# Language-model tower on one core: the opening's gathers, warm-up, first deviations and first gates rearranged, the last tile stored by halves

## The chip, the cores and the metric

One NeuronCore of a Trainium2 chip runs the kernel once per launch. The metric is device time in microseconds (us); lower is better. The profile is of one execution, and its stretches are counted from the start of that execution's span.

## What is computed

The input is 2 x 1024 token numbers. For each of the 2048 tokens the program computes a row of 512 numbers:

```python
h = where(x < 8000, tok_emb[x], codebook[x - 8000] @ proj_w.T)     # 8000 x 512, 4096 x 64
n = layernorm(h)
gates = n @ W_in.T                                                  # 1024 gate channels
a = exp(-8 * sigmoid(gates[512:]) * softplus(a_param))
b = sqrt(1 - a**2) * sigmoid(gates[:512]) * n
h = h + scan(s[t] = a[t] * s[t-1] + b[t])                           # along each sequence
n = layernorm(h)
w = top2(softmax(n @ G))                                            # 8 experts
h = h + sum_e w_e * ((silu(n @ gate_e) * (n @ up_e)) @ down_e + (n @ A_e) @ B_e)
```

## The kernel before, in words

The tokens are handled in four blocks of 512 (`NB`), each of four tiles of 128 tokens (`TT`). A block's rows stand in the SBUF tensor `hidden` (three blocks fit). All large products are split: each operand is stored as a rounded part (`_hi`, written by ScalarE as a copy to fp32r) and a remainder (`_lo`, written by VectorE as a subtraction), and `split_product` (L262 to L265) issues three matmuls: hi by hi, hi by the data's lo, and the weight's lo by hi. So before a product can run, ScalarE and then VectorE must have handled both the weights and the data.

There is no scheduler. Each engine's program is one list written out by hand, and semaphores tie the lists together. What the change touches is the opening (block 0, and the loading of weights beside it), one place on GpSimd's list in the middle, and the last tile.

**The opening.** SyncE's queue loads the token numbers and the gate weights `w_in` in four pieces of 512 KB, the last two only when the text rows of block 0 have landed (L239 to L243), then the expert weights in eight pieces (`ffn_stage`, L199 to L202 and L245 to L253). VectorE turns the numbers into two index tables (L1124 to L1137). GpSimd (POOL) gathers by them, one indirect DMA per tile: a `codebook` row into `latents` and a `tok_emb` row into `hidden` (L1401 to L1408). For block 0 this is done by halves of two tiles: latents, text, latents, text, each half with its own semaphore. Rows that a gather skips must be zero, so VectorE and GpSimd clear the buffers first. VectorE also works out the softplus of `a_param` in 13 tiny steps, with ScalarE's Exp and Ln in between, and then writes `proj_lo`.

TensorE turns the latents (L281), projects them (L291, L292), and VectorE adds the result to `hidden` and takes mean and variance (`embed`: L925, L931, L934). GpSimd makes the inverse deviation from the variance with an addition and a power -0.5 (`inverse_std`, L1428 to L1435). VectorE normalises (`norm_1`, L950, two alternating buffers `normed`), TensorE turns the result (L298), ScalarE writes `x_hi` (L653) and VectorE `x_lo` (L957, called `low_1`). Then come the gates: eight channel groups `m`, for block 0 the groups 0 to 3 by halves of 256 tokens (`gate_group`), the rest by 512. `low_win(m)` (L1113) writes the lower part of group m's weights. Between its pieces of work in the opening TensorE runs transposes of the identity into a bank that nobody reads (`keep_warm`, L267 to L269): 14, 12 and 4.

**The middle.** GpSimd's list (L1442 to L1487) holds, for block 2: clear the rows, gather four tiles of text, then the inverse deviations of block 0's second normalisation (`inverse_std_2(0)`), then gather the latents of block 3. `norm_2(0, ...)` and `turn_2(0, ...)` wait for that deviation.

**The end.** For each tile TensorE sums 15 matmuls of 512 columns (`down_part`), VectorE adds the bank to the rows (`finish`, L1108), and SyncE's queue stores the tile, 256 KB (L257).

## Time and profile before

| | before |
|---|---|
| time, median of 3 runs (lowest to highest) | 316.9 us (316.78 to 317.34) |
| the profiled execution's own time | 317.46 us |
| its span, first to last instruction | 315.7 us |
| TensorE busy | 300.3 us, 95% of the span |
| VectorE, ScalarE, GpSimd busy | 219.6, 137.5, 66.0 us |
| mean granted TensorE clock | 0.995 of full |
| TensorE busy in 0 to 8, 8 to 16, 16 to 20 us | 3.25, 5.26, 2.14 us |
| TensorE busy in 20 to 52 us | 31.7 of 32 us |
| TensorE busy in 52 to 100 us | 46.3 of 48 us |
| TensorE busy in 100 to 300 us | 199.2 of 200 us |
| TensorE busy in 300 to 315.7 us | 12.4 of 15.7 us |

PE is TensorE's matmuls, DVE is VectorE, ACT ScalarE, POOL GpSimd, SP SyncE's queue. A row of the timeline gives start, duration, engine, line, operation, output and input, and in brackets how long the engine had stood idle before it and whom it waited for. Starts of neighbouring rows may overlap by some hundredths, since ends are modelled. Device time is the span and about 1.8 us around it.

### The profile page before, as it was taken

Reading aid. Unit: us, or ns where it says so; the run is one execution under the profiler, and the core shown is the slowest. Engines: PE = TensorE matmul, PEld = TensorE weight load, DVE = VectorE, ACT = ScalarE, POOL = GpSimd, SP = SyncE. Lnnn points to the kernel's source line nnn. Section 1 sums busy time; section 2 is a strip of 40 time slices with the busy share of each in tenths; the row PEclk is TensorE's granted clock in tenths of the full one; section 3 lists DMA queues with packets and bytes.
Section 4 is the critical chain, followed back from the end, with each engine's and each line's share of the span. In section 5 each row is a group of like instructions: output and inputs, shape, how many; then the busy total and the mean of one; then the engine's idle time right before and its main releaser. Section 6 shows DMA issues by size and latency. Waiting matters only on the chain.

```text
span 315.7 us, 4012 instructions
## 1 busy us (share of the span) xinstructions
PE 300.3 (95%) x1494; PEld 250.5 (79%) x1494; DVE 219.6 (70%) x448; ACT 137.5 (44%) x220; POOL 66.0 (21%) x70
## 2 busy tenths in 40 slices
PE   4679999989999999999999999999999999999996
PEld 3569988768887788888888888888888888888874
DVE  4786889969879858661999838641769887346521
ACT  4365799947644313344393303234592302113200
POOL 6878075287020000370020000100000011000000
PEclk9979999999999999999999999999999999999999
DMA  6434710051000002020000001100000002000011
GB/s 187 127 100 138 257 68 6 0 147 44 1 2 1 0 0 102 33 86 2 0 1 2 1 0 66 69 0 0 2 0 0 2 1 100 2 33 0 0 64 71
DMA packets 6739, 13.54 MB, mean 43 GB/s; under 512 B 1754, under 2 KB 2089, under 8 KB 6720
## 3 DMA queue, kind: packets, MB, share of 16 engines
q1 hardware_dynamic: 4496, 10.05, 9.4%
q0 software_dynamic: 1792, 2.91, 3.4%
q10 hardware_dynamic: 432, 0.33, 0.3%
q8 instruction: 12, 0.20, 0.3%
q14 instruction: 7, 0.06, 0.1%
HBM read 10.90 MB, written 4.19 MB: 48 GB/s over the span
## 4 chain that ended last, share of the span: by engine, by line
PE 77%; POOL 7%; issue 7%; DVE 5%; DMA 1%; ACT 1%; POOLq 0%; DVEq 0%
PE ring L263 16%; PE ring L265 16%; PE ring L264 16%; PE rows L263 6%; PE rows L265 6%; PE rows L264 6%; PE turn L298 4%; POOL hidden L1407 2%; PE turn L378 2%; POOL latents L1407 2%; PE ring L370 1%; PE ring L327 1%; PE rows L292 1%; PE rows L291 1%; DMA latents<-codebook,image_idx 1%
## 5 line engine op out<-in xcount | busy, mean ns | idle before, releaser
L263 PE MATMUL ring<-x_hi,ffn_hi 128*128 128x512 f32 x144 | 57.0, 396 | 0.5 <-DVE prod L1096 0.2
L265 PE MATMUL ring<-x_hi,ffn_lo 128*128 128x512 f32 x144 | 56.3, 391 | 0.0
L264 PE MATMUL ring<-x_lo,ffn_hi 128*128 128x512 f32 x144 | 56.1, 390 | 0.0
L1430 POOL TENSOR_SCALAR rstd<-moments 128x4 f32<-128x4 f32 (+1 forms) x10 | 4.9, 491 | 174.6 <-DVE moments L934 174.5
L263 PE MATMUL ring<-xg_hi,win_hi 128*128 128x512 f32 (+1 forms) x108 | 41.0, 380 | 0.1
L264 PE MATMUL ring<-xg_lo,win_hi 128*128 128x512 f32 (+1 forms) x108 | 39.6, 367 | 0.0
L265 PE MATMUL ring<-xg_hi,win_lo 128*128 128x512 f32 (+1 forms) x108 | 39.6, 367 | 0.0
L722 ACT ACTIVATE xg_hi<-prod 128x512 fp32r<-128x512 f32 x20 | 12.6, 630 | 48.2 <-DVE prod L1096 48.2
L263 PEld LDWEIGHTS ring<-x_hi,ffn_hi 128*128 128x128 f32 x144 | 27.1, 188 | 6.7 <-DVE prod L1096 0.7
L263 PE MATMUL rows<-ffn_hi,xg_hi 128*128 128x512 f32 x80 | 31.9, 399 | 0.1
L265 PEld LDWEIGHTS ring<-x_hi,ffn_lo 128*128 128x128 f32 x144 | 27.0, 188 | 5.8
L264 PEld LDWEIGHTS ring<-x_lo,ffn_hi 128*128 128x128 f32 x144 | 27.1, 188 | 5.5
L265 PE MATMUL rows<-ffn_hi,xg_lo 128*128 128x512 f32 x80 | 31.2, 390 | 0.0
L264 PE MATMUL rows<-ffn_lo,xg_hi 128*128 128x512 f32 x80 | 31.2, 390 | 0.0
L1108 DVE TENSOR_TENSOR hidden<-hidden,rows 128x512 f32<-128x512 f32 x16 | 11.0, 687 | 18.8 <-PE rows L265 18.8
L950 DVE TENSOR_SCALAR normed<-hidden,moments,rstd 128x512 f32<-128x512 f32 x32 | 18.4, 606 | 8.2 <-POOL rstd L1433 8.2
L263 PEld LDWEIGHTS ring<-xg_hi,win_hi 128*128 128x128 f32 x108 | 20.4, 188 | 3.7 <-DVE xg_lo L957 0.7
L265 PEld LDWEIGHTS ring<-xg_hi,win_lo 128*128 128x128 f32 x108 | 20.3, 188 | 3.5
L264 PEld LDWEIGHTS ring<-xg_lo,win_hi 128*128 128x128 f32 x108 | 20.4, 189 | 2.9
L1407 POOL DMA_INDIRECT latents<-codebook,image_idx x16 | 20.9, 1307 | 5.5 <-issue 4.2
L1006 DVE TENSOR_TENSOR_SCAN chan<-decay,carry,chan 128x512 f32<-128x512 f32 x16 | 20.6, 1285 | 0.6
L931 DVE BATCH_NORM_STATS2 stats<-hidden 128x6 f32<-128x512 f32 x32 | 20.5, 681 | 0.0
(160 smaller groups left out, 579.0 us busy)
## 6 DMA issues: line engine op xcount, KB each, us to landing
out<-hidden SPq DMA_DIRECT2D x16, 256.0 KB, 2.0
decay<-w_in SPq DMA_DIRECT2D x2, 512.0 KB, 5.0
x_full<-w_in SPq DMA_DIRECT2D x2, 512.0 KB, 3.9
x_full<-w_ffn SPq DMA_DIRECT2D x2, 512.0 KB, 3.8
hidden<-w_ffn SPq DMA_DIRECT2D x2, 512.0 KB, 4.5
prod<-w_ffn SPq DMA_DIRECT2D x2, 512.0 KB, 4.6
prod<-w_ffn SPq DMA_DIRECT2D x2, 256.0 KB, 4.3
chan<-proj ACTq DMA_DIRECT2D x1, 256.0 KB
```

The lines of the kernel that those rows point to most:

```text
L263: pe.matmul(acc, w_hi, x_hi, start=first, stop=False)
L264: pe.matmul(acc, w_hi, x_lo, start=False, stop=False)
L265: return pe.matmul(acc, w_lo, x_hi, start=False, stop=last)
L298: mm = pe.transpose(bank[:, c * P:(c + 1) * P], normed[:, j % 2, c * P:(c + 1) * P], ident[:, :])
L378: mm = pe.matmul(turn[0][:, :], router_w[:, k * 2 * E:k * 2 * E + P], x[:, k, :], start=(x is x2_hi and k == 0), stop=(x is x2_lo and k == ...
L722: act.activation(xg_hi[:, c, :], prod[:, c % 3, :], ACT.Copy)\
L931: dve.bn_stats(stats[:, t, :], row(b, t)).then_inc(done, 1)
L950: dve.tensor_scalar(normed[:, j % 2, :], row(b, j), moments[:, j, 0:1], rstd[:, j, :], ALU.subtract, ALU.mult)\
L1006: dve.tensor_tensor_scan(chan[:, c, :], decay[:, c, :], chan[:, c, :], initial=carry[:, c, :], op0=ALU.mult, op1=ALU.add)\
L1108: dve.tensor_tensor(row(b, j), row(b, j), rows[j % 2][:, :], ALU.add)\
L1407: pool.indirect_dma_start(out=dst(j), out_offset=None, in_=table, in_offset=bass.IndirectOffsetOnAxis(ap=idx[:, t:t + 1], axis=0), bounds_ ...
L1430: pool.tensor_scalar(rstd[:, first:last, :], moments[:, first:last, 1:2], EPS, None, ALU.add).then_inc(done, 1)
```

## The change

1. **A trial gather.** The first thing on GpSimd's list, after four small memsets, is a gather of 128 times row 0 of the codebook into the buffer `normed` (semaphore `trial_in`). VectorE waits for it just before `norm_1(0, 0)`, which overwrites that buffer. The large memset of block 1's rows leaves GpSimd's list; VectorE clears them in two parts (`cleared`). `select` is cleared between two gathers.
2. **Products of zeros ahead of the work.** `keep_warm` issues fp32r matmuls of 128 columns of the cleared `router_w` by itself in place of transposes: 44 from the moment `router_w` is clear (not waiting for the identity), then 20, and no third group.
3. **First deviations by ScalarE.** For block 0's first normalisation ScalarE takes the square root of variance plus epsilon (`deviation`), VectorE the reciprocal (`invert`). The square root's table is loaded by a dummy before `proj_hi`. GpSimd no longer computes these two.
4. **Upper parts first.** Group 0 of block 0, and of the later blocks, runs its eight matmuls with `x_hi` first and waits for `x_lo` only before the last four (`gate_group_early`).
5. **Order and queues.** `a_param` is loaded on SyncE's queue ahead of `w_in` instead of on ScalarE's ahead of `proj`. `low_win` 2 to 5 each stand later in VectorE's list. The first piece of the expert weights goes to free rows of `hidden` and waits for nothing; the next two go to `x_full`; so `full_1(1, ...)` waits for one more `low_ffn`.
6. **The middle.** Text of block 2 is gathered two tiles, then `inverse_std_2(0)`, then two tiles.
7. **The end.** The last tile's product runs as two halves of 256 columns in two banks (`last_down`), each added and stored by itself.

GpSimd's list at the start of the program, before (DMA is a gather; the numbers are elements per partition; L1430 is the first inverse deviation):

```order
L1442 MEMSET latents 128x512
L1443 MEMSET quarter 128x1
L1444 MEMSET minus_half 128x4
L1445 MEMSET router_w 128x192
L1446 MEMSET hidden 128x2048
L1407 DMA latents<-codebook,image_idx 128x64 x2
L1407 DMA hidden<-tok_emb,text_idx 128x512 x2
L1407 DMA latents<-codebook,image_idx 128x64 x2
L1407 DMA hidden<-tok_emb,text_idx 128x512 x2
L1455 MEMSET select 128x640
L1430 ISA
L1430 TENSOR_SCALAR rstd<-moments 128x2
```

and now:

```order
L1515 MEMSET router_w 128x192
L1516 MEMSET ap_sb 128x1
L1517 MEMSET quarter 128x1
L1520 DMA normed<-codebook,route 128x64
L1524 MEMSET latents 128x512
L1525 MEMSET minus_half 128x4
L1479 DMA latents<-codebook,image_idx 128x64 x2
L1479 DMA hidden<-tok_emb,text_idx 128x512 x2
L1479 DMA latents<-codebook,image_idx 128x64 x2
L1532 MEMSET select 128x640
L1479 DMA hidden<-tok_emb,text_idx 128x512 x2
L1479 DMA latents<-codebook,image_idx 128x64 x4
```

The trial and the memset of `latents` now stand between the small memsets and the first real gather, and no deviation stands between block 0's gathers and block 1's.

VectorE's list from the statistics of block 0's first half to the `x_lo` of the second, before:

```order
L1180 CAST latent_parts<-latents 128x2x64
L1182 TENSOR_TENSOR latent_parts<-latents,latent_parts 128x2x64
L1113 TENSOR_TENSOR win_lo<-decay,win_hi 128x512
L950 TENSOR_SCALAR normed<-hidden,moments,rstd 128x512 x2
L1113 TENSOR_TENSOR win_lo<-decay,win_hi 128x512
L957 TENSOR_TENSOR x_lo<-turn,x_hi 128x4x128 x2
L925 TENSOR_TENSOR hidden<-hidden,rows 128x512 x2
L931 BN_STATS stats<-hidden 128x6 x2
L934 BN_AGGR moments<-stats 128x2 x2
L1113 TENSOR_TENSOR win_lo<-x_full,win_hi 128x512 x2
L950 TENSOR_SCALAR normed<-hidden,moments,rstd 128x512 x2
L957 TENSOR_TENSOR x_lo<-rows,x_hi 128x4x128 x2
```

and now:

```order
L1244 TENSOR_TENSOR latent_parts<-latents,latent_parts 128x2x64
L1030 RECIPROCAL rstd<-route 128x2
L1006 TENSOR_SCALAR normed<-hidden,moments,rstd 128x512 x2
L1174 TENSOR_TENSOR win_lo<-decay,win_hi 128x512
L1013 TENSOR_TENSOR x_lo<-turn,x_hi 128x4x128 x2
L981 TENSOR_TENSOR hidden<-hidden,rows 128x512 x2
L987 BN_STATS stats<-hidden 128x6 x2
L990 BN_AGGR moments<-stats 128x2 x2
L1174 TENSOR_TENSOR win_lo<-decay,win_hi 128x512
L1030 RECIPROCAL rstd<-route 128x2
L1006 TENSOR_SCALAR normed<-hidden,moments,rstd 128x512 x2
L1174 TENSOR_TENSOR win_lo<-x_full,win_hi 128x512
```

One `win_lo` has left the stretch before the first `normed`, and one fewer stands between the first and the second pair.

The diff, cut to its core:

```diff
         @block.sync
             sp.dma_start(ids_sb[:, :], ids).then_inc(ids_in, 16)
+            sp.dma_start(ap_sb[:, 0:1], a_param).then_inc(a_in, 16)
...
             for n in range(NP):
-                if n < 2:
-                    sp.wait_ge(win_lo_ready, 2 * n + 6)
-                if n == 2:
+                if n in (1, 2):
+                    sp.wait_ge(win_lo_ready, 2 * n + 4)
+                if n == 3:
                     sp.wait_ge(text_in, ROWS_IN)
...
+            sp.wait_ge(finished, TT * NB)
+            sp.dma_start(out[TT * NB - 1, :, 0:D // 2], row(NB - 1, TT - 1)[:, 0:D // 2])\
+                .then_inc(stored, 16)
+            sp.wait_ge(finished, TT * NB + 1)
+            sp.dma_start(out[TT * NB - 1, :, D // 2:D], row(NB - 1, TT - 1)[:, D // 2:D])\
+                .then_inc(stored, 16)
...
         @block.tensor
             def keep_warm(n):
                 for _ in range(n):
-                    pe.transpose(ring[3][:, 0:P], ident[:, :], ident[:, :])
+                    pe.matmul(ring[3][:, 0:P], router_w[:, 0:P], router_w[:, 0:P],
+                              start=True, stop=True)
...
+            def gate_group_early(b, h, first_half):
+                x_hi, x_lo = x1_buffers(b)
+                at = halves(h)
+                pe.wait_ge(x1_hi_ready, TT * b + 2 * (h + 1))
+                for k in range(KC):
+                    pe.matmul(ring[0][:, at], win_hi[:, 0, k, :], x_hi[:, k, at],
+                              start=k == 0, stop=False)
+                    pe.matmul(ring[0][:, at], win_lo[:, 0, k, :], x_hi[:, k, at],
+                              start=False, stop=False)
+                pe.wait_ge(x1_lo_ready, TT * b + 2 * (h + 1))
+                for k in range(KC):
+                    mm = pe.matmul(ring[0][:, at], win_hi[:, 0, k, :], x_lo[:, k, at],
+                                   start=False, stop=k == KC - 1)
...
-            keep_warm(14)
+            keep_warm(44)
+            pe.wait_ge(ident_in, 16)
             turn_latents_0(0)
             project(0, 0)
-            keep_warm(12)
+            keep_warm(20)
             turn_latents_0(1)
             turn_1(0, 0)
             turn_1(0, 1)
             project(0, 2)
-            keep_warm(4)
-            pe.wait_ge(x1_lo_ready, 2)
-            for m in range(3):
+            gate_weights(0)
+            gate_group_early(0, 0, True)
+            for m in (1, 2):
...
         @block.scalar
+            def deviation(h):
+                half = slice(2 * h, 2 * h + 2)
+                act.wait_ge(stats1_done, 4 * (h + 1))
+                act.activation(std[:, half, :], moments1[:, half, 1:2], ACT.Sqrt,
+                               bias=eps[:, 0:1]).then_inc(rooted, 1)
...
+            act.wait_ge(pool_set, 4)
+            act.activation(ap_sb[:, 12:13], quarter[:, :], ACT.Sqrt)
             act.activation(proj_hi[:, :], proj_raw, ACT.Copy).then_inc(proj_hi_ready, 1)
...
         @block.vector
+            dve.memset(hidden[:, TT:TT + TT // 2, :], 0.0).then_inc(cleared, 1)
             dve.wait_ge(ids_in, 16)
...
             low_win(1)
+            dve.memset(hidden[:, TT + TT // 2:2 * TT, :], 0.0).then_inc(cleared, 1)
             embed(0, 0)
             split_first(0, 2, 4, (latents_in_0[1], ROWS_IN // 2), 2)
-            low_win(2)
+            invert(0)
+            dve.wait_ge(trial_in, 16)
             norm_1(0, 0)
...
         @block.gpsimd
+            pool.indirect_dma_start(
+                out=normed[:, 0, 0:Q], out_offset=None, in_=codebook,
+                in_offset=bass.IndirectOffsetOnAxis(ap=first_row[:, 0:1], axis=0),
+                bounds_check=VQ - 1, oob_is_err=False).then_inc(trial_in, 16)
...
-            inverse_std(0, moments1, rstd1, stats1_done, rstd1_ready, 0, 0, 2)
             gather_latents(1)
-            inverse_std(0, moments1, rstd1, stats1_done, rstd1_ready, 2, 2, 4)
...
-            gather_text(2)
+            gather_text(2, tiles=(0, 1))
             inverse_std_2(0)
+            gather_text(2, tiles=(2, 3))
             gather_latents(3)
```

## Rows read from the trace of the kernel before

**Rows 1.** Page, part 1: busy time, share of the span, instructions

```profile
PE 300.3 (95%) x1494; PEld 250.5 (79%) x1494; DVE 219.6 (70%) x448; ACT 137.5 (44%) x220; POOL 66.0 (21%) x70
```

**Rows 2.** Windows; then each engine's busy us, granted clock, DMA share, GB/s

```profile
20.00:22.00 2.00, 2.00 (x8) 1.60 (x8) 2.00 (x4) 2.00 (x5) 1.55 (x2) 0.50 0.41 155
...
150.00:250.00 100.00, 100.00 (x485) 83.53 (x484) 72.07 (x150) 45.04 (x72) 2.97 (x4) 1.00 0.03 11
```

**Rows 3.** Timeline of POOL, first 18 us

```profile
4.51 1.27 POOL L1407 DMA_INDIRECT latents<-codebook,image_idx  x1 [1.26 <-DVE text_idx L1136]
...
9.98 1.52 POOL L1407 DMA_INDIRECT latents<-codebook,image_idx  x1 [0.30 <-issue]
11.81 1.00 POOL L1407 DMA_INDIRECT latents<-codebook,image_idx  x1 [0.30 <-issue]
...
14.41 1.00 POOL L1407 DMA_INDIRECT hidden<-tok_emb,text_idx  x1 [0.30 <-issue]
...
16.44 1.22 POOL L1433 TENSOR_TENSOR rstd<-rstd,minus_half 128x2 f32<-128x2 f32 x1
```

**Rows 4.** Timeline of DVE, first 30 us

```profile
3.34 0.17 DVE L1133 TENSOR_TENSOR image_idx<-image_idx,route 128x16 int32<-128x16 int32 x1
...
5.59 0.15 DVE L1144 TENSOR_SCALAR ap_sb<-ap_sb 128x1 f32<-128x1 f32 x1 [1.99 <-DMA ap_sb<-a_param]
...
8.70 0.71 DVE L1172 TENSOR_TENSOR proj_lo<-chan,proj_hi 128x512 fp32r<-128x512 f32 x1
...
12.65 0.69 DVE L925 TENSOR_TENSOR hidden<-hidden,rows 128x512 f32<-128x512 f32 x1 [1.41 <-PE rows L292]
...
15.29 0.30 DVE L934 BATCH_NORM_AGGREGATE moments<-stats 128x2 f32<-128x6 f32 x2
...
15.88 0.26 DVE L1180 CAST latent_parts<-latents 128x128 fp32r<-128x128 f32 x1 [0.29 <-DMA latents<-codebook,image_idx]
...
17.69 1.00 DVE L950 TENSOR_SCALAR normed<-hidden,moments,rstd 128x512 f32<-128x512 f32 x2 [0.63 <-POOL rstd L1433]
...
25.31 1.01 DVE L950 TENSOR_SCALAR normed<-hidden,moments,rstd 128x512 f32<-128x512 f32 x2 [0.62 <-POOL rstd L1433]
...
27.77 1.29 DVE L957 TENSOR_TENSOR x_lo<-rows,x_hi 128x512 fp32r<-128x512 f32 x2 [1.45 <-ACT x_hi L653]
```

**Rows 5.** Timeline of ACT, first 21 us

```profile
6.19 1.28 ACT L788 ACT_TABLE_LOAD   x1
...
18.99 1.17 ACT L653 ACTIVATE x_hi<-turn 128x512 fp32r<-128x512 f32 x2 [1.61 <-PE turn L298]
```

**Rows 6.** Timeline of PE, first 30 us

```profile
10.09 0.69 PE L281 MATMUL ring<-ident,latent_parts 128*128 128x128 f32 x2 [3.95 <-DVE latent_parts L1182]
...
26.50 1.03 PE L298 MATMUL rows<-ident,normed 128*128 128x128 f32 x8
...
29.11 0.39 PE L263 MATMUL ring<-x_hi,win_hi 128*128 128x256 f32 x1
```

**Rows 7.** Chain of waits: start, us, what; two gate matmuls of 256 columns

```profile
22.30 0.21 PE ring L264
...
24.02 0.12 PE ring L265
```

**Rows 8.** Timeline around 60 to 72 us, three engines

```profile
63.29 1.04 POOL L1407 DMA_INDIRECT hidden<-tok_emb,text_idx  x1 [0.79 <-POOL hidden L1469]
...
70.56 1.00 DVE L950 TENSOR_SCALAR normed<-hidden,moments,rstd 128x512 f32<-128x512 f32 x2 [3.03 <-POOL rstd L1433]
...
71.16 1.18 PE L298 MATMUL turn<-ident,normed 128*128 128x128 f32 x8 [1.13 <-DVE normed L950]
```

**Rows 9.** The last sum; DMA issues: count, KB each, median us to landing

```profile
312.54 0.69 DVE L1108 TENSOR_TENSOR hidden<-hidden,rows 128x512 f32<-128x512 f32 x1 [2.71 <-PE rows L265]
...
out<-hidden SPq DMA_DIRECT2D x16, 256.0 KB, 2.0
...
hidden<-tok_emb,text_idx POOLq DMA_INDIRECT x16, 3.3
```

More of the change, by code:

```diff
@@ L185, in tower_program @@
         rstd1_ready = sem("rstd1_ready")
+        rooted = sem("rooted")
+        inverted = sem("inverted")
+        trial_in = sem("trial_in")
         rstd2_ready = sem("rstd2_ready")
@@ L486, in down_part, with last_down @@
                     mm.then_inc(down_done, 1)
+            def last_down(h):
+                b, j = NB - 1, TT - 1
+                cols = slice(h * D // 2, (h + 1) * D // 2)
+                bank = (rows[1], turn[0])[h]
+                for n, c in enumerate(ORDER):
+                    at = DN + c * D
+                    dn = slice(at + cols.start, at + cols.stop)
+                    mm = split_product(bank[:, cols], xg_hi[:, c, j * P:(j + 1) * P],
+                                       xg_lo[:, c, j * P:(j + 1) * P],
+                                       ffn_hi[:, dn], ffn_lo[:, dn], n == 0, n == GC - 1)
+                mm.then_inc(down_done, 1)
             def first_downs(b):
@@ L557, in _ @@
             gate_group(0, 3, halves(0), True)
-            pe.wait_ge(x1_lo_ready, 4)
-            gate_group(0, 0, halves(1))
+            gate_group_early(0, 1, False)
             pe.wait_ge(x1_full, 2)
@@ L795, in _ @@
             high_win(3)
+            deviation(0)
             copy_latents_0(1)
@@ L810, in _ @@
                 .then_inc(router_hi_ready, 1)
+            deviation(1)
             act.activation(ap_sb[:, 12:13], ap_sb[:, 0:1], ACT.Tanh)
@@ L969, in norm_1, with invert @@
                 normalise(b, j, moments1, rstd1, normed1)
+            def invert(h):
+                half = slice(2 * h, 2 * h + 2)
+                dve.wait_ge(rooted, h + 1)
+                dve.reciprocal(rstd1[:, half, :], std[:, half, :]).then_inc(inverted, 1)
             def low_1(b, j):
@@ L1155, in _ @@
             dve.tensor_tensor(col(6), col(6), col(7), ALU.add).then_inc(soft_dve, 1)
+            dve.memset(hidden[:, TT // 2:TT, :], 0.0).then_inc(zeroed, 1)
             dve.wait_ge(soft_act, 2)
@@ L1197, in _ @@
             embed(0, 2)
-            low_win(4)
-            low_win(5)
+            low_win(3)
+            invert(1)
             norm_1(0, 2)
             norm_1(0, 3)
+            low_win(4)
             low_1(0, 2)
             low_1(0, 3)
+            low_win(5)
             split_first(1, 0, TT, (latents_in, ROWS_IN), 4)
@@ L1396, in _ @@
             low_prod(3, 3)
-            for j in range(TT):
+            for j in range(TT - 1):
                 finish(3, j)
+            for h in range(2):
+                cols = slice(h * D // 2, (h + 1) * D // 2)
+                dve.wait_ge(down_done, TT * NB + h)
+                dve.tensor_tensor(row(3, TT - 1)[:, cols], row(3, TT - 1)[:, cols],
+                                  (rows[1], turn[0])[h][:, cols], ALU.add).then_inc(finished, 1)
         @block.gpsimd
@@ L1451, in _ @@
                 gather_latents(0, latents_in_0[h], half)
+                if h:
+                    pool.memset(select[:, :, :].bitcast(F32), 0.0).then_inc(pool_set, 1)
                 pool.wait_ge(zeroed, h + 1)
```

55 lines of the change are left out of this document (29 added, 26 removed).

## The prediction

> **What bounds the kernel now.** I read the page's busy times first: TensorE works 300.3 of 315.7 us [rows 1]. The windows then say where the other 15 us are: none between 150 and 250 us, where it is busy 100.00 of 100.00 us [rows 2]. Only time outside such stretches can be saved: the opening, one hole near 70 us, and what follows the last matmul. For the opening I followed the chain of waits through the timelines of the engines. It runs over GpSimd. The first gather starts at 4.51, although its index table was ready at 3.34 + 0.17 = 3.51; the last gather of block 0 ends at 14.41 + 1.00 = 15.41, and only behind it and a memset comes the inverse deviation, whose second step ends at 16.44 + 1.22 = 17.66 [rows 3], while the moments were there at 15.29 + 0.30 = 15.59 [rows 4]. VectorE normalises at 17.69. Second halves follow: `normed` at 25.31, waiting for GpSimd again, and `x_lo` until 27.77 + 1.29 = 29.06 [rows 4]. From 29.11 [rows 6] TensorE has work almost without a gap; so **what decides is how much earlier than 29.11 this point comes**, and whether the rest moves with it.
>
> **The first turn.** VectorE writes `proj_lo` at 8.70 to 9.41 [rows 4] and reaches the split of the first latents behind it; the turn is at 10.09 [rows 6]. `proj_lo` hangs on the softplus, and that on `a_param`, which lands at 5.59 [rows 4]. On the queue ahead of `w_in` I let it land with the token numbers, near 3.3. Exp and the steps to the logarithm's input are then done by 4.3, its table load takes 1.28 [rows 5], then comes a new load of the square root's table, 1.28 more, so `proj_hi` can start at 7.2, and `proj_lo` ends near 8.5: 0.9 us earlier. The added memset of 1024 columns ahead of the indices delays them by some 0.15.
>
> **The trial gather.** The gap from ready indices to the first gather is 4.51 - 3.51 = 1.00, and this gather takes 1.27, against 1.00 for the usual one [rows 3]. But at 63.29, long after the first gather, the gap behind a fulfilled wait is 0.79 as well [rows 8]: most of it seems to belong to every gather behind a wait, not to the first alone. So I take for the trial a gain of 0.2 in the gap and 0.27 in the duration, less the 0.15 of the indices: gathers 0.3 earlier. Its bounds: 0.8 earlier if the whole gap goes; 0.8 later if trial (1.00 + 1.27), memset of `latents` (0.5) and another gap of 1.0 stand in a row from 1.1, which would put the first real gather at 4.9, and its own start-up cost is not saved.
>
> **The first deviation.** Without GpSimd, it takes ScalarE's square root and VectorE's reciprocal, both tiny (I take 0.3 together). It now has cover: VectorE must first split the latents of half 1, and those landed at 15.88, 4.07 after their gather was issued at 11.81 [rows 3, 4]. So with gathers 0.3 earlier, and half of the 0.5 by which the gather at 9.98 was drawn out beside `low_win` (1.52 against 1.00), they land near 15.2. Split 0.55 and reciprocal 0.15 give `norm_1(0, 0)` at **16.0** instead of 17.69. The moments are no later: the first addition waited for TensorE at 12.65 [rows 4]; now it waits for the text of half 0, whose gather is issued near 8.35 and lands 3.3 later [rows 9], 11.65, so the moments are there at 14.6. Bounds of 16.0: 15.2 (moments plus deviation, latents no bound) and 16.8 (gathers 0.8 late).
> The Trainium skill (GPSIMD Engine Reference, Key points) says that GpSimd shares its SBUF interfaces with VectorE and suffers beside two-input instructions. The gather of 1.52 beside the two-input `low_win` agrees. As VectorE's list runs earlier but in the same order, by that rule this gather would stay at 1.52 and the sum lose 0.25.
>
> **From there to the second half.** Between the two pairs of `normed` lay 25.31 - 17.69 = 7.62 us. One `low_win` less (0.63, half of the pair that took 1.26 us there), no wait for GpSimd (0.62), a reciprocal more (0.15): 6.5. So `norm_1(0, 2)` at 22.5. TensorE must not be late there: both `x_hi` were ready 18.99 + 1.17 - 17.69 = 2.47 after the first `normed` [rows 5], so the upper parts start at 18.4, and the 36 half-width matmuls of groups 0 to 2 end at 18.4 + 36 x 0.12 = 22.8 [rows 7], just ahead of the turned second half. Before, it was TensorE that was late: it turned at 26.50 [rows 6] what had been ready from 25.86. From the first `normed` to the end of `x_lo` of a pair I take 3.2, as at 17.69 (to 20.9): 22.5 + 3.2 = 25.7, and group 0's second half starts on its upper parts as TensorE gets free, near **25.8**. **Gain of the opening: 29.11 - 25.8 = 3.3.** What follows needs things that move as well: block 1's gathers start right after block 0's (near 15 instead of 17.85) and its text some 5 us earlier, since the two deviations left GpSimd's list; expert weights are asked for earlier too. VectorE's and ScalarE's lists are the same from there on. I cost all this at nothing; if VectorE falls short, the lower `ffn` parts would be late next.
>
> **Clock.** From 20 to 22 us the granted clock was 0.50, the 1.2 GHz level [rows 2], and a gate matmul took 0.21 us; at 24.02 it took 0.12 [rows 7], the 2.4 GHz level. Before the rise TensorE had been working without pause since 19 us. The 22.8 above supposes 2.4 GHz from the start. Half-speed all the way would be 36 x 0.213 = 7.7 us and end at 26.1. If the rise comes 2.5 us into the groups, 1.25 us are lost, of which about 0.5 are covered, since the data of half 1 aren't turned before 24.
> The Trainium skill (TensorE: Matmul & The Clock Gate, Part 4) says that transposes don't count as activity for the clock gate. By this rule products do what the old warm-up could not; no row here tells the two apart. Its Part 1 lets the level fall again in a long pause; TensorE still pauses between the groups of products, and that is rival A.
>
> **The hole near 70.** TensorE stood 1.13 us for `normed`, VectorE 3.03 for the deviation, because GpSimd first issued four gathers from 63.29 [rows 8]. With two gathers (2.6 us) moved behind it the deviation is ready before TensorE gets there. The moved gathers have cover: their rows are added 8 us later. **Gain 1.1**, between 0 and 1.3.
>
> **Last tile.** 30 matmuls of 256 columns at 0.12 are 3.6 against 15 at 0.227, 3.4: +0.2. The addition behind the last matmul has half the width: 0.69 [rows 9] becomes 0.4, -0.3. The store has half the size; of 2.0 us to landing [rows 9] most should stay, -0.1. Net **-0.2**, between -0.5 and +0.2.
>
> **Sum.** 3.3 + 1.1 + 0.2 = 4.6. The profiled execution took 317.46 (span 315.7), so 312.9; the median of the runs, 316.9, lies 0.56 below it. I forecast the median: 316.9 - 4.6 = **312.3 us**.
>
> **Rivals.**
> A, *the clock or the latents give part of it back*: TensorE pauses between the 44 products and the first turn, and again before the latents of half 1, and enters the gates at 1.2 GHz; or the gathers are no earlier. For: it fell back to 0.50 after such pauses before [rows 2]. Against: more real products. With 0.75 us lost by the clock and 0.5 by the gathers the gain is 3.4: 313.5.
> B, *the hole stays*: once TensorE is earlier, it waits at 70 for another thing, VectorE's list (split lower weights) or the second normalisation. Against: VectorE idled 3.03 us there [rows 8]. Gain 3.5: 313.4.
> C, *more*: the trial takes the whole 1.00 us gap, `norm_1(0, 0)` comes at 15.2 and small waits of TensorE further on vanish: gain 6.0, 310.9.
> D, *slower, the trial's landing*: VectorE's wait for `trial_in` stands before `norm_1(0, 0)`; all of its list, and with it TensorE's, queues behind. 128 reads of one and the same row could serialise. It decides once the landing passes 16.0; each us then costs one, and past 20.6 the kernel is slower. At 22 it gives 318.3. Against: gathers of distinct rows landed in 3 to 4 us, and the trial is issued near 2.
> E, *the rearrangement does nothing of what it says*: TensorE at half speed through all three groups, ending at 26.1, when it turned at 26.50 before; only hole and tail are left: gain 1.7, 315.2.
>
> **How the numbers follow.** The forecast has 0.50, A 0.22, B 0.08, C 0.12, E 0.06, D 0.02. The forecast's own bounds (opening 2.5 to 4.1, hole, tail) give 311.3 to 313.4; the range reaches out to C and past A, **310.4 to 314.3**; outside are D, E and the edges of A and C, under 0.2. About 0.2% (0.6 us) is what a measurement can tell from no change. Every case but D gains more: faster 0.97, same 0.01, slower 0.02.
>
> **What would show it.** First gather near 4.2 (4.51); `norm_1(0, 0)` near 16.0 (17.69), waiting for latents, not for GpSimd; `norm_1(0, 2)` near 22.5; gate matmuls of 256 columns at 0.12 us from the first one on; first matmul of group 0's second half near 25.8; no wait of TensorE at its first turn of block 0's second normalisation; the last addition 0.4 us. It would be wrong if VectorE stood before `norm_1(0, 0)` for the trial, if the gates began at 0.21 us, or if a new wait of TensorE appeared between 26 and 100 us.

## The result and the profile after

| | before | changed |
|---|---|---|
| median (lowest to highest) | 317.12 us (316.78 to 317.68) | 313.84 us (313.64 to 314.55) |
| runs | 4 | 4 |
| profiled execution, its span | 317.46, 315.7 us | 313.94, 312.1 us |

The ratio is 0.9908, interval 0.989 to 0.9925: by the medians the kernel gained 3.3 us of the 4.6 forecast (by the ratio, 2.9). The median lies in the range, 1.5 us above the forecast.

From here on the line numbers are those of the changed kernel. First the page, part 1, of the changed kernel, against [rows 1]:

```profile
PE 306.1 (98%) x1543; PEld 259.5 (83%) x1543; DVE 221.2 (71%) x453; ACT 139.5 (45%) x224; POOL 62.3 (20%) x68
```

TensorE is busy 5.8 us longer in a shorter span: the 64 filling products are 14 us of it, where 30 transposes stood before. The timeline of PE in the opening (in brackets, the idle time before a row and whom the engine waited for):

```profile
1.06 9.65 PE L284 MATMUL ring<-router_w 128*128 128x128 f32 x44 [1.06 <-POOL quarter L1517]
10.51 0.65 PE L297 MATMUL ring<-ident,latent_parts 128*128 128x128 f32 x2
...
12.28 0.63 PE L308 MATMUL rows<-proj_lo,latent_T 128*128 128x512 f32 x1
12.71 0.63 PE L307 MATMUL rows<-proj_hi,latent_T 128*128 128x512 f32 x1
...
13.56 4.36 PE L284 MATMUL ring<-router_w 128*128 128x128 f32 x20
17.72 0.65 PE L297 MATMUL ring<-ident,latent_parts 128*128 128x128 f32 x2
18.16 1.91 PE L314 MATMUL turn<-ident,normed 128*128 128x128 f32 x8
19.73 0.78 PE L307 MATMUL rows<-proj_hi,latent_T 128*128 128x512 f32 x1
...
21.12 0.40 PE L308 MATMUL rows<-proj_lo,latent_T 128*128 128x512 f32 x1
21.36 0.28 PE L362 MATMUL ring<-x_hi,win_hi 128*128 128x256 f32 x1
21.47 0.28 PE L364 MATMUL ring<-x_hi,win_lo 128*128 128x256 f32 x1
...
25.66 1.03 PE L314 MATMUL rows<-ident,normed 128*128 128x128 f32 x8
...
27.98 0.28 PE L362 MATMUL ring<-x_hi,win_hi 128*128 128x256 f32 x1
```

Read the pace, from start to start. The 44 products took 9.65 us, 0.215 us each for 128 columns. What level that is shows in the projections right behind them, at 12.28 and 12.71: 0.43 us for 512 columns, where 512 columns take 0.227 us at 2.4 GHz. The eight turns at 18.16 took 1.57 us until the next row, about 0.2 each. The gates at 21.36 follow each other at 0.12 us for 256 columns, the 2.4 GHz pace. So the level rose only near 21.0, among the projections, 20 us after the products began; behind both groups of products the work ran at the pace of 1.2 GHz.

The kernel before was not at 1.2 GHz all this time. TensorE's timeline before (its own line numbers; the 12 transposes, then the second turn of the latents, the turns of `normed`, and a projection):

```profile
13.18 2.73 PE L269 MATMUL ring<-ident 128*128 128x128 f32 x12
16.52 0.44 PE L281 MATMUL ring<-ident,latent_parts 128*128 128x128 f32 x2 [0.61 <-DVE latent_parts L1182]
18.30 1.23 PE L298 MATMUL turn<-ident,normed 128*128 128x128 f32 x8 [1.34 <-DVE normed L950]
19.17 0.78 PE L291 MATMUL rows<-proj_hi,latent_T 128*128 128x512 f32 x1
```

There the latents' turn took 0.44 us where the change's took 0.65, and the eight turns 0.87 us until the next row, 0.11 each. So the level had risen by 16.5, behind four projections and the 12 transposes. TensorE then stood idle for 0.61 and 1.34 us, and the level fell back near 19.2 (granted clock 0.58 from 19 to 20 us, 0.50 from 20 to 22 [rows 2]) until near 22.6. In the change the same four projections and 20 products stand in that place, and no rise came behind them.

The other thing to see is that neither turn of the latents has a wait in brackets: the data was ready and TensorE was not. VectorE's timeline says since when:

```profile
4.37 0.15 DVE L1206 TENSOR_SCALAR ap_sb<-ap_sb 128x1 f32<-128x1 f32 x1 [0.52 <-DMA ap_sb<-a_param]
...
9.51 0.29 DVE L1244 TENSOR_TENSOR latent_parts<-latents,latent_parts 128x128 fp32r<-128x128 f32 x1
...
15.88 0.19 DVE L1242 CAST latent_parts<-latents 128x128 fp32r<-128x128 f32 x1
...
16.61 1.06 DVE L1006 TENSOR_SCALAR normed<-hidden,moments,rstd 128x512 f32<-128x512 f32 x2
...
24.73 1.00 DVE L1006 TENSOR_SCALAR normed<-hidden,moments,rstd 128x512 f32<-128x512 f32 x2
```

The first split ended at 9.80 and its turn started at 10.51; the second ended near 16.4 and its turn started at 17.72, 1.3 us late, behind the 20 products. `normed` moved from 17.69 [rows 4] to 16.61 and now stands behind no wait for GpSimd. Of these 1.08 us TensorE left 0.14 at the turn of `normed`, which starts at 18.16 for 18.30.

The gathers, from GpSimd's timeline:

```profile
1.75 1.27 POOL L1520 DMA_INDIRECT normed<-codebook,route  x1 [0.67 <-issue]
...
4.54 1.00 POOL L1479 DMA_INDIRECT latents<-codebook,image_idx  x1 [0.94 <-DVE text_idx L1198]
5.85 1.00 POOL L1479 DMA_INDIRECT latents<-codebook,image_idx  x1 [0.30 <-issue]
...
9.76 1.52 POOL L1479 DMA_INDIRECT latents<-codebook,image_idx  x1 [0.30 <-issue]
```

Against [rows 3] the first gather starts no earlier (4.54 for 4.51), its 1.27 us has become 1.00, and the rest is 0.2 us earlier. VectorE never waited for the trial.

The hole near 70 us, timeline of three engines, against [rows 8]:

```profile
64.92 1.11 POOL L1502 TENSOR_SCALAR rstd<-moments 128x4 f32<-128x4 f32 x1 [0.28 <-DVE moments L990]
...
67.50 1.00 DVE L1006 TENSOR_SCALAR normed<-hidden,moments,rstd 128x512 f32<-128x512 f32 x2 [0.95 <-POOL rstd L1505]
...
68.85 1.03 PE L314 MATMUL turn<-ident,normed 128*128 128x128 f32 x8
```

The wait of 1.13 us is gone: `normed` is ready before TensorE gets there. In its place one other wait grew. The longest in the list of TensorE's waits from 30 us on (us in total, times, longest) is now:

```profile
PE turn L343 <- DVE chan L1067: 0.9, 1, 0.9
```

This wait, at 58.36 us, was 0.55 us before, at 59.35. VectorE's list (four scans of block 0) sets it, so of the 1.13 us that group 0's second half came earlier (27.98 for 29.11 [rows 6]) 0.99 arrived there.

**Where the 3.6 us of span went.** 0.99 from the opening; 1.32 more at the turn near 70 (71.16 - 68.85 = 2.31 in all); about 0.8 more in small steps until the last tile; and at the end 0.66 us less from the last addition to the end of the span (315.7 - 312.54 = 3.16, now 312.1 - 309.60 = 2.50), of which about 0.2 goes back into the narrower matmuls. The last addition, VectorE's timeline:

```profile
309.60 0.42 DVE L1469 TENSOR_TENSOR hidden<-hidden,turn 128x256 f32<-128x256 f32 x1 [1.38 <-PE turn L279]
```

So hole, tail and later steps gave some 2.6 us where 1.3 was forecast, and the opening 1.0 to 1.1 where 3.3 was. The experiments are mostly about the opening.

### The profile page after: what moved, and what is told of

It reads as the page before. It is cut to its first block, busy times and chain, and to the rows that moved or that the text cites. A ratio compares the mean times of both kernels' runs of the same rounds, so it can differ in the third digit from the quotient of the medians.

```text
span 312.1 us, 4121 instructions
## 1 busy us (share of the span) xinstructions
PE 306.1 (98%) x1543; PEld 259.5 (83%) x1543; DVE 221.2 (71%) x453; ACT 139.5 (45%) x224; POOL 62.3 (20%) x68
## 4 chain that ended last, share of the span: by engine, by line
PE 92%; DVE 5%; ACT 1%; issue 1%; POOL 0%; DVEq 0%; POOLq 0%
PE ring L277 17%; PE ring L279 17%; PE ring L278 17%; PE rows L277 6%; PE rows L279 6%; PE rows L278 6%; PE ring L284 4%; PE turn L314 4%; PE turn L409 2%; DVE chan L1067 2%; PE rows L307 2%; PE rows L308 1%; PE ring L401 1%; PE ring L343 1%; DVE chan L1062 1%; PE ring L368 1%
## 5 line engine op out<-in xcount | busy, mean ns | idle before, releaser
L277 PE MATMUL ring<-xg_hi,win_hi 128*128 128x512 f32 x84 | 33.6, 400 | 0.0
L278 PE MATMUL ring<-xg_lo,win_hi 128*128 128x512 f32 x84 | 32.8, 391 | 0.0
L279 PE MATMUL ring<-xg_hi,win_lo 128*128 128x512 f32 x84 | 32.8, 390 | 0.0
L277 PE MATMUL rows<-ffn_hi,xg_hi 128*128 128x512 f32 (+1 forms) x80 | 31.4, 392 | 0.1
L279 PE MATMUL rows<-ffn_hi,xg_lo 128*128 128x512 f32 (+1 forms) x80 | 30.7, 384 | 0.0
L278 PE MATMUL rows<-ffn_lo,xg_hi 128*128 128x512 f32 (+1 forms) x80 | 30.7, 383 | 0.0
L1479 POOL DMA_INDIRECT latents<-codebook,image_idx x16 | 19.7, 1230 | 5.4 <-issue 4.5
L1479 POOL DMA_INDIRECT hidden<-tok_emb,text_idx x16 | 18.2, 1138 | 5.6 <-issue 4.0
L1013 DVE TENSOR_TENSOR x_lo<-turn,x_hi 128x512 fp32r<-128x512 f32 x18 | 11.9, 687 | 10.4 <-ACT x_hi L698 10.4
L739 ACT ACTIVATE decay<-ring 128x512 f32<-128x512 f32 x16 | 9.5, 596 | 21.0 <-PE ring L279 21.0
```

The source lines that it names most:

```text
L277: pe.matmul(acc, w_hi, x_hi, start=first, stop=False)
L278: pe.matmul(acc, w_hi, x_lo, start=False, stop=False)
L279: return pe.matmul(acc, w_lo, x_hi, start=False, stop=last)
L1013: dve.tensor_tensor(x_lo[:, 0:KC, tok], bank[:, :].rearrange("p (c t) -> p c t", c=KC), x_hi[:, 0:KC, tok].bitcast(F32), ALU.subtract)\
L1479: pool.indirect_dma_start(out=dst(j), out_offset=None, in_=table, in_offset=bass.IndirectOffsetOnAxis(ap=idx[:, t:t + 1], axis=0), bounds_ ...
```

## Experiments

Each kernel is compared with runs of the kernel before from the same batch: median 317.31 us for fewer products, none, ones, and 22 and 10 wide ones; 317.03 for 29 and 18 wide ones, no trial, the middle and the whole tile; 317.13 for the other four. Each ratio is to that. The change itself ran in a batch of its own (317.12), so differences from it between batches are given by medians and by ratios where the two disagree.

### Fewer products, and none

```diff
-            keep_warm(44)
+            keep_warm(38)
...
-            keep_warm(20)
+            keep_warm(12)
```

> 38 and 12 products of zeros in place of 44 and 20; nothing else. Theory 'in the way': at 0.215 us each (44 took 9.45 us, 20 took 4.3 us) the products hold TensorE beyond the moment at which the data is there. Then the first turn comes at 9.85 (10.51), the second at 16.5 (17.72), group 0's second half near 26.8 (27.98), and the time falls by about 1.2 us, to 312.6. Rival 'needed for the clock': with fewer products the rise to 2.4 GHz, seen near 20.8, comes later, the first gate matmuls take 0.21 us, and the time is 313.8 or more.

The second kernel leaves both calls out.

> No products of zeros at all. 'In the way', with products that do nothing for the clock: the data-bound times of the run with 38 and 12 (first turn 9.85, second 16.5), the rise some 3 us after the real work begins at 16.5, and 312.6 us. 'Needed for the clock': a later rise, near 22 to 23, the first 12 to 24 gate matmuls at 0.21 us, 1 to 2 us lost against the run with 38 and 12.

With 38 and 12: 313.32 us (312.94 to 313.64), ratio 0.9864 (0.9838 to 0.989). With none: 313.81 us (312.77 to 314.02), ratio 0.9875 (0.9843 to 0.9907). TensorE's timeline without products:

```profile
9.93 0.66 PE L297 MATMUL ring<-ident,latent_parts 128*128 128x128 f32 x2 [9.93 <-DVE latent_parts L1242]
...
16.17 0.69 PE L297 MATMUL ring<-ident,latent_parts 128*128 128x128 f32 x2 [2.97 <-DVE latent_parts L1242]
...
20.38 0.41 PE L362 MATMUL ring<-x_hi,win_hi 128*128 128x256 f32 x1
20.59 0.41 PE L364 MATMUL ring<-x_hi,win_lo 128*128 128x256 f32 x1
```

Now TensorE waits for the data and both turns come earlier, by 0.6 and 1.55 us, as one theory had it. But the eight upper matmuls of group 0 run at 0.21 us; the level rises near 22.2, and group 0's second half starts at 27.8, only 0.2 us earlier than with the products. With 38 and 12 it is much the same: turns at 9.99 and 15.96, gates at 0.21 us from 20.21, a rise near 22.2, the second half at 27.73, and a gain of 0.5 us in the median where 1.2 was expected. Both theories held in part, and cancel: the 64 products delay the data and bring the rise little forward. In time they are worth nothing by the medians (313.84 with, 313.81 without); by the ratios the kernel without them is 1.0 us ahead, but the intervals touch.

### Ones instead of zeros

```diff
+            dve.memset(route_w[:, :, :].bitcast(F32), 1.0).then_inc(warm_set, 1)
...
-                    pe.matmul(ring[3][:, 0:P], router_w[:, 0:P], router_w[:, 0:P],
+                    pe.matmul(ring[3][:, 0:P], route_w[:, 0, :], route_w[:, 0, :],
```

> The products multiply ones in place of zeros (a tensor that VectorE sets first, which delays its list by up to 0.5 us); same number, same 128 columns. If zeros are why nine microseconds of products left TensorE at 1.2 GHz: the pace changes inside the first group from 0.215 to about 0.1 us, the group ends before 9, the rise is there long before 20.8, and the time is about 312.5 to 313. If the value doesn't matter: 44 products in 9.5 us again, and 313.8 to 314.3 us.

314.06 us (to 315.06), ratio 0.9904 (0.9876 to 0.9932), as the change. The 44 products took 9.65 us again, and the level rose near 23.1 in the profiled execution, the slowest of the three. It isn't the zeros.

### Wide products, then wide ones without a pause

```diff
+            dve.memset(route_w[:, :, :].bitcast(F32), 0.0).then_inc(warm_set, 1)
...
-            keep_warm(44)
+            keep_warm(22)
...
-                    pe.matmul(ring[3][:, 0:P], router_w[:, 0:P], router_w[:, 0:P],
+                    pe.matmul(ring[3][:, :], route_w[:, 0, :], route_w[:, :, :],
...
-            keep_warm(20)
+            keep_warm(10)
```

> Products of zeros of 512 columns in place of 128, half as many (22 and 10), with the same added VectorE memset. If the narrow form (0.215 us for 128 columns, twice what a real matmul's 0.21 for 256 columns would give) is why the clock stayed low: the pace changes from 0.43 to 0.23 within the first group, which ends near 7 to 8, and the time is 312.5 to 313. If zeros are the reason: 22 products in 9.5 us, 10 in 4.3, rise near 20.8 again, 313.8 to 314.3 us.

312.39 us (312.1 and 312.67), ratio 0.9838 (0.9804 to 0.9873). TensorE's timeline:

```profile
1.44 6.91 PE L285 MATMUL ring<-route_w 128*128 128x512 f32 x22 [1.44 <-DVE route_w L1185]
10.14 0.41 PE L298 MATMUL ring<-ident,latent_parts 128*128 128x128 f32 x2 [1.79 <-DVE latent_parts L1246]
...
19.08 0.36 PE L363 MATMUL ring<-x_hi,win_hi 128*128 128x256 f32 x1
19.27 0.28 PE L365 MATMUL ring<-x_hi,win_lo 128*128 128x256 f32 x1
```

At 0.43 us each throughout, 22 products would take 9.4 us; they took 6.91. The same group, in a window from 4.9 us on:

```profile
4.59 3.76 PE L285 MATMUL ring<-route_w 128*128 128x512 f32 x15
```

The first seven, from 1.44 to 4.59, came 0.45 us apart, these 15 about 0.24 apart: the rise came near 4.9. The gates run at 0.12 from the first one on. Zeros of 512 columns do what zeros, or ones, of 128 columns did not, though both kept the engine without a gap. After the pause of 1.79 us the level fell again; the windows of this kernel (granted clock is the third number from the end) show it:

```profile
12.00:13.00 1.00, 1.00 (x4) 0.81 (x3) 1.00 (x3) 0.01 (x1) 1.00 (x2) 0.50 0.39 64
...
15.00:16.00 1.00, 1.00 (x5) 0.64 (x3) 0.19 (x1) 0.17 (x1) 0.87 (x1) 0.93 0.55 154
```

With 29 and 18 products there is no pause before the first turn:

> The run with 512-column products of zeros, but 29 and 18 of them in place of 22 and 10, so that at 2.4 GHz they last until the data is there (1.44 to about 10.1, 12.1 to about 16.3). Theory 'TensorE's pauses let the level fall': with no pause it stays at 2.4 GHz from the first rise on, the windows from 11 to 15 us show 1.00 in place of 0.50; but the opening is then bound by the latents of half 1 (landed at 15.8), so the time stays within 0.3 us of 312.4. Rival: the fall at 11.8 came from something else; then the 18 run at 0.43 us each until a new rise, end after 18 and cost over 1 us: 313.5.

312.17 us (312.09 to 312.36), ratio 0.985 (0.9824 to 0.9876). The same window of this kernel:

```profile
12.00:13.00 1.00, 1.00 (x6) 0.81 (x5) 1.00 (x2) 0.37 (x1) 1.00 (x2) 1.00 0.25 49
```

The level holds at 1.00, and the pace agrees: the 18 products take 4.29 us, 0.23 each. Here the rise came near 6.6, though the products begin at 1.44 as they do with 22 and 10 (in a third such kernel, without upper parts first, near 7.6). Yet the gates start at 19.11, as without it, since in both kernels VectorE now waits for the latents of half 1:

```profile
15.82 0.26 DVE L1244 CAST latent_parts<-latents 128x128 fp32r<-128x128 f32 x1 [0.66 <-DMA latents<-codebook,image_idx]
...
16.58 1.00 DVE L1007 TENSOR_SCALAR normed<-hidden,moments,rstd 128x512 f32<-128x512 f32 x2
...
23.16 1.00 DVE L1007 TENSOR_SCALAR normed<-hidden,moments,rstd 128x512 f32<-128x512 f32 x2
```

### The kernel before with wide products

```diff
-                    pe.transpose(ring[3][:, 0:P], ident[:, :], ident[:, :])
+                    pe.matmul(ring[3][:, :], route_w[:, 0, :], route_w[:, :, :],
+                              start=True, stop=True)
...
-            keep_warm(14)
+            keep_warm(29)
...
-            keep_warm(12)
+            keep_warm(18)
...
-            keep_warm(4)
```

> The kernel before with 29, 18 and no products of zeros of 512 columns in place of 14, 12 and 4 transposes, and nothing else changed. If the clock decides: TensorE enters the gates at 2.4 GHz near 21 in place of at 1.2 GHz at 22.1, but the chain over GpSimd is untouched: norm_1(0, 0) still at 17.7, norm_1(0, 2) near 24.7, so 0.5 to 1.2 us faster than the kernel before, 315.8 to 316.6 in place of 317.0. If the clock alone would have given the whole gain of the opening (2.5 us): 314.5.

316.32 us (316.23 to 317.0), ratio 0.9978 (0.9967 to 0.999): 0.8 us, within what was expected if the clock decides. The first `normed` came earlier than expected, at 17.06 for 17.7: GpSimd's third latents gather took 1.00 us for 1.52 and its power step 0.77 for 1.22. So not all of the 0.8 us need be the clock's. The clock alone is worth little where the data is late: `normed` of the second half comes at 24.67, after 0.62 us for GpSimd's deviation, and TensorE waits 0.62 us for `x_lo` at 20.32. Clock and data pay together.

### The parts, one at a time

**Without the trial gather** (its `indirect_dma_start` and VectorE's wait for `trial_in` removed).

> The changed kernel without its trial gather and without VectorE's wait for it. 'The trial saves only the first gather's longer run': first gather at 4.4 to 4.55 and 1.27 us long, the later ones some 0.2 to 0.3 later than with the trial; as TensorE's products bound both turns anyway, the time is that of the changed kernel within 0.2 (313.8). Rival 'it saves code loading': first gather at 5 or later, everything behind it 0.5 to 1 us later and the time 314.3 or more.

314.88 us (314.1 to 315.11), ratio 0.9926 (0.9905 to 0.9948), which the change's interval touches: 1.0 us above the change by the medians, 0.6 by the ratios, where 0.2 was expected. GpSimd's timeline without the trial:

```profile
4.29 1.27 POOL L1478 DMA_INDIRECT latents<-codebook,image_idx  x1 [2.72 <-DVE text_idx L1198]
5.87 1.00 POOL L1478 DMA_INDIRECT latents<-codebook,image_idx  x1 [0.30 <-issue]
```

The second gather starts at 5.87, with the trial at 5.85. The indices are ready at 3.38 without the trial and at 3.84 with it, so the gap is 0.91 without and 0.70 with: the trial takes 0.21 from the gap and 0.27 from the duration, and the indices come 0.46 later. VectorE's timelines show why, first the kernel without it, then the change:

```profile
3.12 0.17 DVE L1195 TENSOR_TENSOR image_idx<-image_idx,route 128x16 int32<-128x16 int32 x1
```

```profile
3.12 0.52 DVE L1195 TENSOR_TENSOR image_idx<-image_idx,route 128x16 int32<-128x16 int32 x1
```

The step starts at the same time and takes 0.52 us for 0.17 (the one before it, 0.65 for 0.17). In the change GpSimd's memset of `latents` stands beside them, from 3.02 to 3.56, pushed there by the trial; without it, it is over at 1.53. What slows this profiled run is the clock: the level rose near 22.9 for 21.0, and group 0's second half came at 28.80 for 27.98, with the same starts up to 20.3. The moment of the rise varies with narrow products, in kernels whose opening is otherwise alike (21.0 in the change, 22.9 here, 22.6 and 21.8 in the next two), so time alone can't settle a part this small here; the trace can.

**The middle put back** (`gather_text(2)` whole ahead of `inverse_std_2(0)`).

> The changed kernel with all four text gathers of block 2 ahead of inverse_std_2(0) again. If the hole near 70 us is what the split closed: TensorE waits about 1.1 to 1.3 us for normed near 70, and the time is 1.1 to 1.3 above the changed kernel's, 315.0. If the hole had gone anyway with the earlier opening: 313.8.

315.54 us (315.15 to 316.1), ratio 0.9946 (0.9921 to 0.997): 1.2 (by the ratios) to 1.7 us (by the medians) slower than the change. Part of that is the later rise: TensorE is already 0.69 us behind the change at 58 us (59.05 for 58.36). At the turn near 70 it is 2.01 behind (70.86 for 68.85), so 1.32 belong to the middle. Its list of TensorE's waits has the old one again:

```profile
PE turn L314 <- DVE normed L1006: 1.2, 1, 1.2
```

**The last tile whole** (one product, one addition, one store).

> The changed kernel with the last tile summed, added and stored whole, as before. The traces give the halves 0.66 us behind the last matmul (3.16 before, 2.50 after, to the span's end) less 0.2 for 30 narrower matmuls: 0.4 to 0.5 slower than the changed kernel, 314.3. If the forecast of 0.2 was right: 314.0.

314.71 us (314.7 to 315.1), ratio 0.9932 (0.9906 to 0.9957): 0.8 to 0.9 slower in time, though the two intervals overlap. In the trace the last addition starts 3.1 us ahead of the span's end, for 2.50 with halves; less the 0.2 of matmuls that is 0.4. The other 0.4 is the opening: with its rise near 21.8 this kernel is 0.37 us behind the change at 58 us (58.73 for 58.36).

**First deviations back on GpSimd**, in the kernel with 29 and 18 wide products (`deviation`, `invert` and the square root's dummy out, `inverse_std` for both halves back on GpSimd's list).

> The run with 29 and 18 wide products, but the first deviations computed by GpSimd as before (two steps behind the gathers of block 0, and again behind the latents of block 1). If that is what bound the opening before: norm_1(0, 0) at 17.6 in place of 16.6, norm_1(0, 2) later as well, group 0's second half about 1.0 to 1.5 later, and 313.3 to 313.8 us against 312.2. If the deviation doesn't matter once TensorE is at 2.4 GHz: 312.2 to 312.5.

314.96 us (314.81 to 315.19), ratio 0.9928 (0.9909 to 0.9948): 2.5 to 2.8 us slower than its base, well over what either theory allowed. VectorE's timeline:

```profile
17.25 1.00 DVE L1003 TENSOR_SCALAR normed<-hidden,moments,rstd 128x512 f32<-128x512 f32 x2 [0.70 <-POOL rstd L1501]
...
24.58 1.00 DVE L1003 TENSOR_SCALAR normed<-hidden,moments,rstd 128x512 f32<-128x512 f32 x2 [0.93 <-POOL rstd L1501]
```

The second `normed` is 1.42 us later than in the base, and with TensorE at 2.4 GHz nothing covers that: it waits 0.81 and 0.94 us for the two. The lag against the base is 1.6 us at 28 us, 2.1 at the next normalisation's turn (44.70 for 42.64) and 2.3 at 58.85 (for 56.58); block 1's gathers stand behind these deviations, and its text is issued from 24.74 on for 21.02. In TensorE's list the wait at 58 us grew from 0.94 to 1.16 and one for VectorE's `prod` from 0.2 to 0.6; that the late gathers cause them is not shown.

**No upper parts first**, same base (all groups wait for `x_lo`, in the later blocks too).

> The run with 29 and 18 wide products, without upper parts first, in all blocks. In block 0 the gates then wait for x_lo, near 19.8 in place of 19.1, but TensorE is idle before the second pair's turn (23.75) for some 0.3 us, which takes up half. In the later blocks each first group waited some 0.3 us for x_lo before. Theory 'small but real, in the later blocks': 0.5 to 0.9 us slower, 312.7 to 313.1. Rival 'hidden': 312.2 to 312.4.

313.45 us (313.28 to 314.0), ratio 0.9882 (0.9861 to 0.9903): 1.0 to 1.3 us slower, above both theories. TensorE's timeline shows the wait that the upper parts cover (block 1's latents are turned at 28.49 for 27.84, so about half of it lies in the opening; some 0.1 us of that comes with this kernel's later rise, at `normed`'s turn, 17.32 for 17.18):

```profile
19.93 0.39 PE L278 MATMUL ring<-x_hi,win_hi 128*128 128x256 f32 x1 [0.64 <-DVE x_lo L1016]
```

### A version put together from these runs

On the base with wide products: no trial; `route_w` cleared first by GpSimd, so the products start earlier, 24 and 16 of them; block 1's first clearing behind the indices; `proj_hi` ahead of the square root's table.

```diff
-            pool.memset(first_row[:, :], 0).then_inc(pool_set, 1)
+            pool.memset(route_w[:, :, :].bitcast(F32), 0.0).then_inc(pool_set, 1)
...
-            act.wait_ge(pool_set, 4)
-            act.activation(ap_sb[:, 12:13], quarter[:, :], ACT.Sqrt)
             act.wait_ge(proj_in, 16)
             act.activation(proj_hi[:, :], proj_raw, ACT.Copy).then_inc(proj_hi_ready, 1)
+            act.wait_ge(pool_set, 4)
+            act.activation(ap_sb[:, 12:13], quarter[:, :], ACT.Sqrt)
```

> The version that the runs point to: no trial gather; 24 and 16 products of zeros of 512 columns, on a tensor that GpSimd clears in the time of the trial; VectorE's first clearing of block 1's rows behind the indices; proj_hi ahead of the square root's table load. Expected: indices ready at 3.5, first gather near 4.0 (4.54), first turn near 9.1 (10.53), latents of half 1 near 15.3 (15.8), norm_1(0, 0) at 16.1 (16.6), and 311.5 to 311.9 us against 312.2. Rival: the gathers gain nothing (a gap of 1 us as before): 312.1 to 312.3.

312.11 us (311.88 to 312.23), ratio 0.9836 (0.982 to 0.9852): the lowest median, 1.7 us under the change, but not told apart from 312.17; 311.5 to 311.9 was expected. TensorE's timeline:

```profile
9.25 0.41 PE L297 MATMUL ring<-ident,latent_parts 128*128 128x128 f32 x2 [0.56 <-DVE latent_parts L1244]
...
18.69 0.35 PE L362 MATMUL ring<-x_hi,win_hi 128*128 128x256 f32 x1
...
25.72 0.28 PE L362 MATMUL ring<-x_hi,win_hi 128*128 128x256 f32 x1
```

Its opening is 0.5 us faster (group 0's second half at 25.72, for 26.20 with 29 and 18), and the span 0.2. What the opening gains, VectorE doesn't deliver later; in the list of TensorE's waits 0.2 us has become 0.6:

```profile
PE ring L277 <- DVE prod L1157: 0.6, 1, 0.6
```

## Why the prediction was right or wrong

**The clock: the step that failed.** The forecast had gate matmuls "at 0.12 us from the first one on" and them starting at 18.4. In the change they did run at 0.12 from the first, but only because they started at 21.36, 2.96 us late. The failure is one step earlier: I took the products of 128 columns for something that raises the clock and costs nothing, and priced neither their own length nor turns and projections at half speed. The first addition, which the forecast had waiting for the text until 11.65, waited 0.94 us for TensorE and began at 13.02, so the moments were there at 15.97 and not at 14.6. I had also misread the kernel before: I took its transposes for a warm-up that had not worked, while its turns at 16.52 and 18.30 ran at 2.4 GHz, and the half speed from 19.2 to 22.6 came after pauses of 0.61 and 1.34 us. The kernel with 29 and 18 wide products, whose gates start at 19.11, splits the difference of 2.25 us: its second turn is at 16.61 for 17.72 (1.11 from products that end after the data), and from there to the gates it takes 2.50 for 3.64 us (1.14 from the clock). A row was there to see: the first 14 transposes before took 3.25 us, 0.23 each, and I never priced the products by it. Forecast for the opening 3.3, measured 1.1.

The Trainium skill (TensorE: Matmul & The Clock Gate, Part 4) says that transposes don't count as activity; I took from it that products would. The traces don't bear that out: the kernel before had its rise behind four projections and 12 transposes, the change had none behind the same projections and 20 products. Part 1 of that page of the Trainium skill makes the warm-up a matter of time and not of the number of matmuls. The trace does not agree: 44 products of 128 columns ran 9.65 us without a gap, with zeros and with ones, and the projections behind them still took 0.43 us, while the 22 products of 512 columns had the rise within their 6.91 us. Part 1 also says that the moment of the rise varies from run to run; here it did between kernels with the same opening, each profiled once, 21.0 to 22.9.

**The data's chain: right.** With the clock held, the steps behind it came out: `norm_1` at 16.58 and 23.16 (forecast 16.0 and 22.5), 6.58 between them (forecast 6.5), and 312.17 us (forecast 312.3). In the last kernel they are 16.16 and 22.67, and group 0's second half starts at 25.72 (forecast 25.8). The 0.6 us that separated the two is the latents of half 1: landed at 15.8, not 15.2. That 312.17 comes so close to 312.3 is in part luck: the opening gains 2.9 us there (26.20 for 29.11), not 3.3, and the steps that the forecast left out make up for it. (18.4 + 36 x 0.12 is 22.7, not 22.8; nothing hangs on it.)

**Trial gather: mis-sized.** Forecast 0.3 us, measured 0.02 in the trace. Its effects on gap and duration were right (0.21 and 0.27 for 0.2 and 0.27), but they were paid back by indices 0.46 us later, beside a memset that the trial had pushed there. Rival D didn't occur.

**The gather of 1.52 us.** I took half of its lengthening to go; in the change it stayed, as it would by the rule of the Trainium skill (GPSIMD Engine Reference, Key points) on shared SBUF interfaces. But it is not that simple: in two kernels with the same pair of `low_win` beside it (38 and 12 products; no trial) it took 1.00, and the pair 1.31 and 1.35 instead of 1.29. Which of the two gives way wasn't settled.

**`a_param`: half right.** It landed at 4.37, not 3.3, and `proj_lo` ended at 9.24, not 8.5. It hardly mattered in the change, since TensorE wasn't free until 10.51.

**The hole: right.** Forecast 1.1; the trace shows 1.3, and the experiment 1.2 to 1.7 in time, 1.3 in its trace. Rival B is out: no other wait took its place at 70; the wait at 58 us grew by 0.39, which is part of what rival B priced, in another place.

**The tail: direction right, size small.** Forecast 0.2; the traces show 0.4 to 0.5, and the 0.8 to 0.9 in time has the later rise in it. The addition gave 0.27 (0.69 to 0.42) as forecast, and the other 0.39 of the 0.66 us lie in the store and what is behind it, where I allowed 0.1.

**Upper parts in later blocks: left out.** I spoke of them for block 0 alone. They are worth 1.0 to 1.3 us altogether, about half of it behind the opening, where 0.8 us came in small steps. The traces put most of these steps there: from 118 to 207 us the change gets 0.68 us further ahead of the kernel before (from 2.46 to 3.14), and the kernel with 29 and 18 products 0.69 further ahead of the same one without upper parts first. With the tail this covered part of what the clock lost, which is why the total was off by 1.3 us and not by 2.2. That the median lies in the range is owed to this, not to the mechanism forecast for the opening. Rival A had the time (313.5) and the name of the cause, the clock, but not the mechanism: TensorE paused only once, for 0.56 us at 11.72, and the level had not yet risen, so it could not fall.

## What to carry to other kernels

Price filling work like real work: it occupies its engine's queue, so it must end when the data arrives, and at the pace it really has. If it is there to raise TensorE's clock, read from the pace of the rows behind it, not from the granted clock alone, whether it did: here 32 to 47 products of 512 columns had both turns of the latents at 2.4 GHz, and 50 to 64 of 128 columns left both at 1.2 GHz. A faster clock is worth much only if the data comes early enough to use it. When several parts cover each other, test each on the version in which the others hold: the ScalarE deviations are worth 2.5 us or more there.

## What the runs showed that I had not expected

- 44 fp32r products of 128 columns, 9.65 us without a gap, left TensorE at 1.2 GHz pace; with 512 columns, running from 1.44 on, it was at the 2.4 GHz pace from 4.9, 6.6 or 7.6 us on. Zeros or ones made no difference. Why the two forms differ was not tested, and width alone is not the whole of it: the kernel before had a rise by 16.5 us, behind 12 transposes of 128 columns.
- A 128-column product took 0.215 us at the lower level, half of the 0.43 us of 512 columns, though it has a quarter of the columns.
- The granted clock reads 1.00 in the windows of the change from 3 to 20 us, while every matmul there has the pace of 1.2 GHz:

```profile
7.00:9.00 2.00, 2.00 (x11) 2.00 (x11) 1.13 (x6) 1.99 (x5) 1.54 (x2) 1.00 0.23 42
```

- Small VectorE steps were drawn out beside a GpSimd memset: 0.17 us became 0.52 and 0.65. Before the change they took 0.46 to 0.59, beside another one.
- The gap between ready indices and the first gather, 0.9 to 1.0 us, is mostly not a start-up cost: it was still 0.70 after a trial gather, and 0.80 at 62 us.
